# The router and the expert choice one step sooner, and the inverse roots of both norms as exp(-½·ln) on ScalarE

## The chip, the cores and the metric

The kernel runs on one core of a Trainium2 chip. The metric is device time in microseconds (us) of one execution, of which the median over several runs is given. The engines are TensorE (PE), VectorE (DVE), ScalarE (ACT), GpSimd (POOL) and the queue engine SyncE (SP). Each runs its own stream of instructions in order, and they wait for one another through semaphores.

## The reference

Input `x` and `ctx` are 8 batches x 256 tokens x 256 features. An mLSTM-like cross attention with 8 heads is added to `x`, then a mixture of 8 experts with two choices for each token:

```python
x = x + mlstm(layernorm(x), ctx, ctx, ...)      # per head: attention with a decay matrix and no softmax
#   h = (C / normalizer) @ v ; (h - mean) / sqrt(var + 1e-5) * ln_scale
x = x + ffn(layernorm(x), Wr, br, W1, b1, W2, b2)
#   (x - mean) / sqrt(var + 1e-5) are the rows that the router and the experts see
#   logits = rows @ Wr + br ; topv, topi = top_k(logits, 2) ; gates = softmax(topv)
#   rank   = running count of tokens of each expert ; keep rank < cap = 512
#   out[token] += gate * (gelu(rows @ W1 + b1) @ W2 + b2)
```

The two norms that matter here are that of `h` (mean and variance over 256 features) and that of the attended `x`, called x1 below.

## The kernel before

The work has three stages. First, all of `x` and `ctx` is loaded, normed and turned, and the gates are computed (up to 46 us). Second, a loop over 16 units of 128 tokens does the attention and everything up to the scatter of the normed rows into slots of the experts in HBM (46 to about 163 us). Third, the experts run one after the other, bound by TensorE. The change touches the second stage alone.

The second stage is a software pipeline written out by hand. There is one loop `for step in range(STEPS)` in the stream of every engine, with `STEPS = UNITS + 5 = 21`. `batch_at(step, lag)` gives batch b where `step = 2b + lag`, so each part of a batch of 256 tokens (two units) has its lag, and even lags fall in even steps. The order of the code within a step is the order in which the engine does it; nothing reorders it. In words, with the lag in brackets:

- VectorE: every step the product of scores and decay `cmat` (L831). Even steps: `earlier_keys` (2, L771), `slots_of` (6, L720 to L738: rank, slot and gates of the chosen experts), `heads_joined` (2, L781 to L802: divides the heads, takes mean and variance of `h`, raises `h_stats`). Odd steps: `x1_of` (3, L811 to L821: needs the inverse root `rs_h`, makes x1, raises `x1_stats`), `routing` (5, L745 to L762: logits, the top two, one-hot `sel`, running counts `before`, raises `picked`).
- GpSimd: `decayed_keys` (-3, L408). For lag 3, variance plus eps (L434), power -½ (L435), `nb_1` = -mean·root (L437). Scatter of lag 6, each batch four indirect DMAs (L420), and between its two halves the inverse root of `h` (lag 2, L445 and L446).
- ScalarE: `rowT` (5, L563), `oT_sb` (every step, L568), `row` (4, the normed rows, L574), `q_diag` (L508), `gexp` (6, the exponential for the gates, L549), `decay` (L555), `state` (0, L588), `o_sb` (1, L596).
- TensorE: attend (L1020), scores of the step (L956), the decay's logarithm for the next (L1006, L1009), `turn_back` (L1030), then the rank sums (6, L1046 and L1048), the router (5, L1055), the state (0, L1065), the turning of `row` (4, L1074), the state's product (1, L1081).

A batch therefore crosses the engines like this: `x1_stats` (VectorE) to the root and `nb_1` (GpSimd) to `row` (ScalarE) to the turn (TensorE) to `rowT` (ScalarE) to the router (TensorE) to `routing` (VectorE) to the rank sums (TensorE) and `gexp` (ScalarE) to `slots_of` (VectorE) to the scatter (GpSimd). When the last batch, b = 7, is scattered, SyncE loads the slots of the first expert and the third stage begins.

## Time and profile before

| | us |
|---|---|
| median of 3 runs (lowest, highest) | 374.29 (373.77, 374.59) |
| the profiled execution's own time | 373.96 |
| span of its trace | 372.2 |
| busy in the span: PE, DVE, ACT, POOL | 302.1, 237.4, 195.6, 202.8 |

The page divides the span in 40 slices of 9.3 us. These are its first three rows of engines and the granted clock of TensorE, in tenths of full speed:

```profile
PE   0696589898978762308999999999999999999970
...
DVE  6751757999888998403665676765667656675320
...
PEclk9999569999999996555999999999999999999995
```

Slices 5 to 16 are the loop: VectorE is at 7 to 9 tenths there. In slices 16 to 18 the last batch goes through alone and almost all stands still; from slice 19 on TensorE is full.

### The profile page before, as it was taken

Reading aid. Unit: us, or ns where it says so; the run is one execution under the profiler, and the core shown is the slowest. Engines: PE = TensorE matmul, PEld = TensorE weight load, DVE = VectorE, ACT = ScalarE, POOL = GpSimd, SP = SyncE. Lnnn points to the kernel's source line nnn. Section 1 sums busy time; section 2 is a strip of 40 time slices with the busy share of each in tenths; the row PEclk is TensorE's granted clock in tenths of the full one; section 3 lists DMA queues with packets and bytes.
Section 4 is the critical chain, followed back from the end, with each engine's and each line's share of the span. In section 5 each row is a group of like instructions: output and inputs, shape, how many; then the busy total and the mean of one; then the engine's idle time right before and its main releaser. Section 6 shows DMA issues by size and latency. Waiting matters only on the chain.

```text
span 372.2 us, 6391 instructions
## 1 busy us (share of the span) xinstructions
PE 302.1 (81%) x2161; PEld 255.8 (69%) x2161; DVE 237.4 (64%) x633; ACT 195.6 (53%) x373; POOL 202.8 (54%) x272
## 2 busy tenths in 40 slices
PE   0696589898978762308999999999999999999970
PEld 0564357676666641306999998999989999998960
DVE  6751757999888998403665676765667656675320
ACT  1346556674676530303666665666656566665500
POOL 3460621337655574652833584855948559485670
PEclk9999569999999996555999999999999999999995
DMA  6940292002202212726535543455534542000110
GB/s 194 352 157 2 72 341 69 30 30 86 87 30 69 76 66 80 232 71 236 169 87 178 163 150 123 141 168 170 154 123 143 157 160 75 21 23 14 50 56 14
DMA packets 34248, 43.00 MB, mean 116 GB/s; under 512 B 4354, under 2 KB 27600, under 8 KB 34088
## 3 DMA queue, kind: packets, MB, share of 16 engines
...
q8 instruction: 17, 0.28, 0.3%
q14 instruction: 15, 0.12, 0.1%
...
## 4 chain that ended last, share of the span: by engine, by line
PE 60%; DVE 15%; issue 6%; POOL 6%; DMA 5%; ACT 3%; SPq 1%; POOLq 0%; DVEq 0%; ACTq 0%
PE ps_s L1116 25%; PE ps_a L1133 11%; PE ps_f L1133 5%; PE ps_o L1133 5%; DMA x_all<-in_x_dram 3%; POOL slots L420 3%; DVE cmat L831 3%; PE ps_x L1095 2%; PE ps_a L1147 2%; DVE x_all L811 1%; PE ps_f L944 1%; PE ps_o L1020 1%; PE ps_s L956 1%; DVE stat L795 1%; ACT row L574 1%
## 5 line engine op out<-in xcount | busy, mean ns | idle before, releaser
L888 DVE TENSOR_TENSOR w_lo<-w_raw,w_hi 128x512 fp32r<-128x512 f32 x56 | 44.7, 798 | 57.3 <-ACT w_hi L622 57.2
L616 ACT ACTIVATE g_f<-ps_s,b_cols 128x512 f32<-128x512 f32 x64 | 44.1, 688 | 63.5 <-PE ps_s L1116 63.2
L895 DVE TENSOR_TENSOR g_lo<-g_f,g_hi 128x512 fp32r<-128x512 f32 x64 | 50.8, 794 | 5.1 <-ACT g_hi L626 5.1
L1116 PE MATMUL ps_s<-x_hi,w_hi 128*128 128x512 f32 x128 | 52.1, 407 | 0.7 <-DVE x_lo L852 0.7
L481 POOL DMA_INDIRECT out_dram<-res,token x32 | 33.7, 1052 | 33.2 <-DVE res L879 26.4
L1116 PE MATMUL ps_s<-x_hi,w_lo 128*128 128x512 f32 x128 | 51.3, 401 | 0.0
L1116 PE MATMUL ps_s<-x_lo,w_hi 128*128 128x512 f32 x128 | 51.3, 400 | 0.0
L471 POOL DMA_INDIRECT acc<-out_dram,token x32 | 34.0, 1063 | 27.3 <-DMA out_dram<-res,token 19.0
L420 POOL DMA_INDIRECT slots<-row,slot_i x32 | 32.5, 1017 | 29.8 <-DVE row L738 22.9
L626 ACT ACTIVATE g_hi<-g_f 128x512 fp32r<-128x512 f32 x64 | 39.8, 622 | 0.3
L622 ACT ACTIVATE w_hi<-w_raw 128x512 fp32r<-128x512 f32 x56 | 34.8, 622 | 0.0
L476 POOL TENSOR_TENSOR acc<-acc,bias_w 128x256 f32<-128x256 f32 x32 | 33.0, 1058 | 0.2
L1133 PE MATMUL ps_a<-w_lo,g_hi 128*128 128x256 f32 x112 | 31.7, 283 | 0.0
L1133 PE MATMUL ps_a<-w_hi,g_hi 128*128 128x256 f32 x112 | 31.6, 282 | 0.0
L1133 PE MATMUL ps_a<-w_hi,g_lo 128*128 128x256 f32 x112 | 31.6, 282 | 0.0
L461 POOL TENSOR_SCALAR bias_w<-b_b,gate_w 128x256 f32<-128x256 f32 x32 | 22.5, 716 | 14.5 <-DMA b_b<-in_L_ffn_b_dram 9.3
L1116 PEld LDWEIGHTS ps_s<-x_lo,w_hi 128*128 128x128 f32 x128 | 24.6, 192 | 5.8
L1116 PEld LDWEIGHTS ps_s<-x_hi,w_hi 128*128 128x128 f32 x128 | 24.8, 194 | 4.3 <-issue 1.1
L1116 PEld LDWEIGHTS ps_s<-x_hi,w_lo 128*128 128x128 f32 x128 | 24.7, 193 | 3.4
L831 DVE TENSOR_TENSOR cmat<-ps_s,decay 128x1024 f32<-128x1024 f32 x16 | 19.6, 1224 | 7.2 <-PE ps_s L956 6.2
L1133 PEld LDWEIGHTS ps_a<-w_hi,g_hi 128*128 128x128 f32 x112 | 21.1, 188 | 2.7
L1133 PEld LDWEIGHTS ps_a<-w_lo,g_hi 128*128 128x128 f32 x112 | 21.1, 188 | 2.1
...
## 6 DMA issues: line engine op xcount, KB each, us to landing
...
```

What stands on the lines that cost most here:

```text
L420: nc.gpsimd.indirect_dma_start(slots, bass.IndirectOffsetOnAxis(ap=slot_i[:, b % 2, c:c + 1], axis=0), row[:, b % ROWS, i, :], None, bound ...
L471: nc.gpsimd.indirect_dma_start(acc[:, t, :], None, out_rows, bass.IndirectOffsetOnAxis(ap=token[:, e % 3, t:t + 1], axis=0), bounds_check= ...
L476: nc.gpsimd.tensor_tensor(acc[:, t, :], acc[:, t, :], bias_w[:, t, :], ALU.add).then_inc(acc_ready, 1)
L481: nc.gpsimd.indirect_dma_start(out_rows, bass.IndirectOffsetOnAxis(ap=token[:, e % 3, t:t + 1], axis=0), res[:, t, :], None, bounds_check= ...
L616: nc.scalar.activation(g_f[:, g % 3, :], ps_s[:, (g % 2) * CAP:(g % 2 + 1) * CAP], ACT.Gelu, bias=b1_cols[:, g:g + 1]).then_inc(gelu_done, 1)
L622: nc.scalar.activation(w_hi[(e + 1) % 2][:, j, :], w_raw[:, j, :], ACT.Copy).then_inc(w_hi_ready, 1)
L626: nc.scalar.activation(g_hi[:, g % HJ, :], g_f[:, g % 3, :], ACT.Copy).then_inc(g_hi_ready, 1)
L831: nc.vector.tensor_tensor(cmat[:, u % 2, :], ps_s[:, :], decay[:, u % 2, :], ALU.mult).then_inc(c_ready, 1)
L888: nc.vector.tensor_tensor(w_lo[(e + 1) % 2][:, j, :], w_raw[:, j, :], w_hi[(e + 1) % 2][:, j, :].bitcast(F32), ALU.subtract).then_inc(w_lo ...
L895: nc.vector.tensor_tensor(g_lo[:, g % HJ, :], g_f[:, g % 3, :], g_hi[:, g % HJ, :].bitcast(F32), ALU.subtract).then_inc(g_lo_ready, 1)
L1116: last = mm(bank, a, b[:, s, k, :], start=(n == 0), stop=(n == 3 * KC - 1))
L1133: last = mm(out_bank(t), a[:, g % HJ, cols], b, start=(j == 0 and n == 0), stop=(j == HJ - 1 and n == 2))
```

## The change

Three things are done together.

First, the pipeline is shortened from 21 to 20 steps. The turning of `row` stays at lag 4 but moves ahead in TensorE's step; `rowT`, the router and `routing` go from lag 5 to lag 4; rank sums, `gexp`, `slots_of` and the scatter go from lag 6 to lag 5. `routing` now stands in even steps behind `heads_joined`, and `slots_of` in odd steps behind `x1_of`.

Second, both inverse roots are computed by ScalarE as exp(-½·ln(var + eps)), the eps as a bias from a small tile `ln_eps`; GpSimd keeps only `nb_1`.

Third, `picked` is raised as soon as `sel` stands, before the two running counts; the counts raise a new semaphore `counted`. The rank sums of the second half then add `sel` of the first half in one more product in place of the new count.

```diff
...
         eps_half = sb("eps_half", [P, LDG], F32, first)
+        ln_eps = sb("ln_eps", [P, 1], F32, first)
         gates = sb("gates", [P, NT, 2 * NH], F32, first)
...
         row_turned, rowT_ready = sem("row_turned"), sem("rowT_ready")
-        ranked = sem("ranked")
+        rs_1_ready = sem("rs_1_ready")
+        ranked, counted = sem("ranked"), sem("counted")
         router_done, picked, gexp_ready, placed = sem("router_done"), sem("picked"), sem("gexp_ready"), sem("placed")
...
         UNITS = NT
-        STEPS = UNITS + 5
+        STEPS = UNITS + 4
         NSMALL = 8
...
             nc.gpsimd.memset(eps_half[:, :], -0.5)
+            nc.gpsimd.memset(ln_eps[:, :], LN_EPS)
             link(nc.gpsimd.memset(ident[:, :], 0.0))
...
                 if (b := batch_at(step, 3)) is not None:
-                    pool.wait_ge(x1_stats, b + 1)
                     if b >= 1:
                         pool.wait_ge(row_ready, b)
-                    link(nc.gpsimd.tensor_scalar(rs_1[:, :], mv_1[:, :, 1], LN_EPS, None, ALU.add))
-                    link(nc.gpsimd.tensor_tensor(rs_1[:, :], rs_1[:, :], eps_half[:, 0:2], ALU.pow))
+                    pool.wait_ge(x1_stats, b + 1)
+                    pool.wait_ge(rs_1_ready, b + 1)
                     for i in range(2):
...
                     last.then_inc(x1_rstd, 1)
-                if step == UNITS + 1:
+                if (b := batch_at(step, 5)) is not None:
+                    scatter(b, [0] if step == UNITS - 1 else range(2))
+                if step == UNITS:
                     scatter(5, [1])
-                if (b := batch_at(step, 6)) is not None:
-                    scatter(b, [0])
-                if (b := batch_at(step, 2)) is not None:
-                    pool.wait_ge(h_stats, b + 1)
-                    link(nc.gpsimd.tensor_scalar(rs_h[:, :], mv_h[:, :, 1], LN_EPS, None, ALU.add))
-                    nc.gpsimd.tensor_tensor(rs_h[:, :], rs_h[:, :], eps_half[:, 0:2], ALU.pow).then_inc(h_rstd, 1)
-                if (b := batch_at(step, 6)) is not None and b != 5:
-                    scatter(b, [1])
...
+            act.wait_ge(consts, 2)
+            def inverse_root(rs, mv):
+                link(nc.scalar.activation(rs[:, :], mv[:, :, 1], ACT.Ln, bias=ln_eps[:, 0:1]))
+                return nc.scalar.activation(rs[:, :], rs[:, :], ACT.Exp, scale=-0.5)
             def pair_exp(b):
...
             for step in range(STEPS):
-                if (b := batch_at(step, 5)) is not None:
-                    act.wait_ge(row_turned, b + 1)
-                    if b >= 1:
-                        act.wait_ge(router_done, b)
-                    nc.scalar.activation(rowT[:, :, :], ps_r.rearrange("p (k s) -> p k s", k=KC), ACT.Copy).then_inc(rowT_ready, 1)
                 if 0 <= step - 1 < UNITS:
...
                     diag_queries(step + 1)
-                if (b := batch_at(step, 6)) is not None and b <= 5:
+                if (b := batch_at(step, 5)) is not None and b <= 5:
                     pair_exp(b)
...
                     decay_exp(step + 1)
+                if (b := batch_at(step, 4)) is not None:
+                    act.wait_ge(row_turned, b + 1)
+                    if b >= 1:
+                        act.wait_ge(router_done, b)
+                    nc.scalar.activation(rowT[:, :, :], ps_r.rearrange("p (k s) -> p k s", k=KC), ACT.Copy).then_inc(rowT_ready, 1)
                 if (b := batch_at(step, 0)) is not None:
...
                                          ).then_inc(o_taken[0], 1)
-                if (b := batch_at(step, 5)) is not None and b >= 6:
+                if (b := batch_at(step, 2)) is not None:
+                    act.wait_ge(h_stats, b + 1)
+                    inverse_root(rs_h, mv_h).then_inc(h_rstd, 1)
+                if (b := batch_at(step, 3)) is not None:
+                    act.wait_ge(x1_stats, b + 1)
+                    inverse_root(rs_1, mv_1).then_inc(rs_1_ready, 1)
+                if (b := batch_at(step, 4)) is not None and b >= 6:
                     pair_exp(b)
...
                     dve.wait_ge(ranked, b)
-                link(nc.vector.tensor_tensor(sel[:, :, :], hot[:, b % 2, :, 0, :], hot[:, b % 2, :, 1, :], ALU.add))
+                nc.vector.tensor_tensor(sel[:, :, :], hot[:, b % 2, :, 0, :], hot[:, b % 2, :, 1, :], ALU.add).then_inc(picked, 1)
+                dve.wait_ge(picked, b + 1)
                 link(nc.vector.tensor_tensor(before[:, 2 * b + 1, :], before[:, 2 * b, :], sel[:, 0, :], ALU.add))
                 nc.vector.tensor_tensor(before[:, 2 * b + 2, :], before[:, 2 * b + 1, :], sel[:, 1, :], ALU.add
-                                        ).then_inc(picked, 1)
+                                        ).then_inc(counted, 1)
...
                     earlier_keys(b)
-                if (b := batch_at(step, 6)) is not None:
-                    slots_of(b)
                 if (b := batch_at(step, 2)) is not None:
...
                 if (b := batch_at(step, 5)) is not None:
+                    slots_of(b)
+                if (b := batch_at(step, 4)) is not None:
                     routing(b)
...
                     turn_back(step - 1)
-                if (b := batch_at(step, 6)) is not None:
+                if (b := batch_at(step, 4)) is not None:
+                    pe.wait_ge(row_ready, b + 1)
+                    if b >= 1:
+                        pe.wait_ge(hot_ranked, b)
+                    for k in range(KC):
+                        for i in range(2):
+                            last = nc.tensor.transpose(ps_r[:, (2 * k + i) * P:(2 * k + i + 1) * P],
+                                                       row[:, b % ROWS, i, k * P:(k + 1) * P], ident[:, :])
+                    last.then_inc(row_turned, 1)
+                if (b := batch_at(step, 5)) is not None:
                     pe.wait_ge(picked, b + 1)
+                    if b >= 1:
+                        pe.wait_ge(counted, b)
                     for i in range(2):
-                        mm(ps_r[:, 64 + i * E:64 + (i + 1) * E], stri[:, :], sel[:, i, :], start=True, stop=False,
-                           skip_group_check=True)
-                        last = mm(ps_r[:, 64 + i * E:64 + (i + 1) * E], ones_b[:, :], before[:, 2 * b + i, :], start=False,
-                                  stop=True, skip_group_check=True)
+                        at = ps_r[:, 64 + i * E:64 + (i + 1) * E]
+                        mm(at, stri[:, :], sel[:, i, :], start=True, stop=False, skip_group_check=True)
+                        if i == 1:
+                            mm(at, ones_b[:, :], sel[:, 0, :], start=False, stop=False, skip_group_check=True)
+                        last = mm(at, ones_b[:, :], before[:, 2 * b, :], start=False, stop=True, skip_group_check=True)
                     last.then_inc(ranked, 1)
-                if (b := batch_at(step, 5)) is not None:
-                    pe.wait_ge(rowT_ready, b + 1)
-                    for i in range(2):
-                        for k in range(KC):
-                            last = mm(ps_r[:, i * E:(i + 1) * E], rowT[:, k, i * P:(i + 1) * P], wr_sb[:, k, :],
-                                      start=(k == 0), stop=(k == KC - 1), skip_group_check=True)
-                    last.then_inc(router_done, 1)
                 if (b := batch_at(step, 0)) is not None:
...
                 if (b := batch_at(step, 4)) is not None:
-                    pe.wait_ge(row_ready, b + 1)
-                    if b >= 1:
-                        pe.wait_ge(hot_ranked, b)
-                    for k in range(KC):
-                        for i in range(2):
-                            last = nc.tensor.transpose(ps_r[:, (2 * k + i) * P:(2 * k + i + 1) * P],
-                                                       row[:, b % ROWS, i, k * P:(k + 1) * P], ident[:, :])
-                    last.then_inc(row_turned, 1)
+                    pe.wait_ge(rowT_ready, b + 1)
+                    for i in range(2):
+                        for k in range(KC):
+                            last = mm(ps_r[:, i * E:(i + 1) * E], rowT[:, k, i * P:(i + 1) * P], wr_sb[:, k, :],
+                                      start=(k == 0), stop=(k == KC - 1), skip_group_check=True)
+                    last.then_inc(router_done, 1)
                 if (b := batch_at(step, 1)) is not None:
```

What stands in a row on ScalarE in the middle of the loop, for one batch of two steps, before:

```order
L568 ACTIVATE oT_sb<-ps_o 128x512
L574 ACTIVATE row<-x_all,nb,rs 128x256 x2
L508 ACTIVATE q_diag<-xcT,q_side 128x2x128 x2
L549 ACTIVATE gexp<-gdiff 128x2
L555 ACTIVATE decay<-ps_a 128x1024
L588 ACTIVATE state<-ps_f 32x2x33 x4
L563 ACTIVATE rowT<-ps_x 128x512
L568 ACTIVATE oT_sb<-ps_o 128x512
L508 ACTIVATE q_diag<-xcT,q_side 128x2x128 x2
L555 ACTIVATE decay<-ps_a 128x1024
L596 ACTIVATE o_sb<-ps_x 128x264
```

And now:

```order
L547 ACTIVATE rs<-mv,ln_eps 128x2
L548 ACTIVATE rs<-rs 128x2
L566 ACTIVATE oT_sb<-ps_o 128x512
L572 ACTIVATE row<-x_all,nb,rs 128x256 x2
L504 ACTIVATE q_diag<-xcT,q_side 128x2x128 x2
L558 ACTIVATE decay<-ps_a 128x1024
L585 ACTIVATE rowT<-ps_x 128x512
L591 ACTIVATE state<-ps_f 32x2x33 x4
L547 ACTIVATE rs_h<-mv_h,ln_eps 128x2
L548 ACTIVATE rs_h<-rs_h 128x2
L566 ACTIVATE oT_sb<-ps_o 128x512
L504 ACTIVATE q_diag<-xcT,q_side 128x2x128 x2
```

`rowT` has moved ahead of `state` and stands for the batch whose `row` was made three instructions earlier. Two pairs of small instructions (`rs`, `rs_h`) stand ahead of the two copies `oT_sb`. `gexp` is now in the odd step, behind the last row shown.

TensorE at the router in the last full even step before the end (`ps_x<-ident,row` turns the rows, `wr_sb` is the router, `ps_o` attends, `ps_s` are the scores, `ps_f` is the state), before:

```order
L1030 MATMUL ps_x<-ident,oT_sb 128x128 x4
L1046 MATMUL ps_x<-sel,stri 128x8
L1048 MATMUL ps_x<-before,ones_b 128x8
L1046 MATMUL ps_x<-sel,stri 128x8
L1048 MATMUL ps_x<-before,ones_b 128x8
L1065 MATMUL ps_f<-v_aug,kdec 128x132 x2
L1074 MATMUL ps_x<-ident,row 128x128 x4
L1020 MATMUL ps_o<-cmat,v_aug 64x128 x8
L956 MATMUL ps_s<-q_diag,xcT 128x256 x4
L1030 MATMUL ps_x<-ident,oT_sb 128x128 x4
L1055 MATMUL ps_x<-wr_sb,rowT 128x8 x4
```

And now:

```order
L1040 MATMUL ps_x<-ident,oT_sb 128x128 x4
L1059 MATMUL ps_x<-ident,row 128x128 x4
L1080 MATMUL ps_f<-v_aug,kdec 128x132 x2
L1087 MATMUL ps_x<-wr_sb,rowT 128x8 x4
L1030 MATMUL ps_o<-cmat,v_aug 64x128 x8
L966 MATMUL ps_s<-q_diag,xcT 128x256 x4
```

The turn and the router of one batch now stand in one step, and the next attend and scores stand behind the router.

VectorE ahead of `x1_of` of the last batch (`h_sb` is the end of `heads_joined`, `x_all` the start of `x1_of`), before:

```order
L802 SCALAR_TENSOR_TENSOR h_sb<-h_sb,mv_h,lns 128x256 x2
L811 SCALAR_TENSOR_TENSOR x_all<-h_sb,rs_h,x_all 128x256 x2
L816 BN_STATS stat<-x_all 128x6 x2
L821 BN_AGGR mv<-stat 128x2 x2
L745 TENSOR_TENSOR logits<-ps_x,br_b 128x16
```

And now:

```order
L812 SCALAR_TENSOR_TENSOR h_sb<-h_sb,mv_h,lns 128x256 x2
L754 TENSOR_TENSOR logits<-ps_x,br_b 128x16
L757 MAX top<-logits 128x8 x2
L760 MAX_INDEX topi<-top,logits 128x8 x2
L761 TENSOR_TENSOR gdiff<-top 128x2
L763 CAST topf<-topi 128x4
L764 TENSOR_TENSOR hot<-iota_e,topf 128x32
L769 TENSOR_TENSOR sel<-hot 128x16
L771 TENSOR_TENSOR before<-before,sel 128x8
L772 TENSOR_TENSOR before<-before,sel 128x8
L821 SCALAR_TENSOR_TENSOR x_all<-h_sb,rs_h,x_all 128x256 x2
```

The whole `routing` of batch 6 has moved from behind `x1_of` of batch 7 to ahead of it.

## Rows read from the trace of the kernel before

**Rows 1.** windows: us, busy us (instructions) by engine, PE clock, DMA share, GB/s
```profile
122.15:133.80 11.65, 9.61 (x95) 7.46 (x94) 10.85 (x43) 5.93 (x15) 6.67 (x11) 1.00 0.20 66
```

**Rows 2.** timeline, VectorE, the product of scores and decay: start us, duration us
```profile
85.78 1.22 DVE L831 TENSOR_TENSOR cmat<-ps_s,decay 128x1024 f32<-128x1024 f32 x1
...
98.07 1.22 DVE L831 TENSOR_TENSOR cmat<-ps_s,decay 128x1024 f32<-128x1024 f32 x1
...
110.16 1.22 DVE L831 TENSOR_TENSOR cmat<-ps_s,decay 128x1024 f32<-128x1024 f32 x1
...
122.16 1.23 DVE L831 TENSOR_TENSOR cmat<-ps_s,decay 128x1024 f32<-128x1024 f32 x1
```

**Rows 3.** timeline, VectorE, one batch: in brackets idle before and releaser
```profile
100.90 0.25 DVE L821 BATCH_NORM_AGGREGATE mv<-stat 128x2 f32<-128x6 f32 x2
...
101.07 0.14 DVE L745 TENSOR_TENSOR logits<-ps_x,br_b 128x16 f32<-128x16 f32 x1
...
102.87 1.23 DVE L831 TENSOR_TENSOR cmat<-ps_s,decay 128x1024 f32<-128x1024 f32 x1
...
105.56 0.17 DVE L734 TENSOR_SCALAR gdiff<-gexp 128x2 f32<-128x2 f32 x1 [0.35 <-ACT gexp L549]
```

**Rows 4.** timeline, VectorE, first instruction of three parts of an even step
```profile
80.07 0.42 DVE L771 TENSOR_TENSOR f_sb<-ps_f,qfac 128x264 f32<-128x264 f32 x1
...
80.41 0.19 DVE L720 TENSOR_TENSOR hotrank<-hot,ps_x 128x32 f32<-128x32 f32 x1
...
81.81 0.43 DVE L781 TENSOR_TENSOR o_sb<-ps_x,f_sb 128x264 f32<-128x264 f32 x1
```

**Rows 5.** lines, ScalarE, 73.7 to 134 us: busy us, mean ns | idle before
```profile
L555 ACT ACTIVATE decay<-ps_a 128x1024 f32<-128x1024 f32 x10 | 10.1, 1010 | 0.4 <-PE ps_a L1009 0.4
...
L508 ACT ACTIVATE q_diag<-xcT,q_side 128x256 f32<-128x256 f32 x20 | 9.0, 500 | 0.0
...
L574 ACT ACTIVATE row<-x_all,nb,rs 128x256 f32<-128x256 f32 x10 | 5.5, 592 | 10.0 <-POOL nb L437 10.0
...
L563 ACT ACTIVATE rowT<-ps_x 128x512 f32<-128x512 f32 x6 | 3.6, 597 | 0.1
...
L549 ACT ACTIVATE gexp<-gdiff 128x2 f32<-128x2 f32 x5 | 0.9, 187 | 0.0
```

**Rows 6.** timeline, TensorE: router, attend, scores
```profile
85.21 0.96 PE L1055 MATMUL ps_x<-wr_sb,rowT 128*128 128x8 f32 x8
...
87.06 1.09 PE L1020 MATMUL ps_o<-cmat,v_aug 128*64 128x128 f32 x16 [0.34 <-DVE cmat L831]
...
88.08 1.14 PE L956 MATMUL ps_s<-q_diag,xcT 64*128 64x256 f32 x8
```

**Rows 7.** timeline, GpSimd's decayed keys and VectorE's small difference, two batches
```profile
89.20 0.63 POOL L408 TENSOR_TENSOR kdec<-c_all,kfac 128x256 f32<-128x256 f32 x1
...
89.52 0.35 DVE L752 TENSOR_TENSOR gdiff<-top 128x2 f32<-128x2 f32 x1
...
101.81 0.14 DVE L752 TENSOR_TENSOR gdiff<-top 128x2 f32<-128x2 f32 x1
```

**Rows 8.** timeline, ScalarE, the one logarithm of the kernel before
```profile
35.99 0.31 ACT L534 ACTIVATE fabs<-fabs 128x128 f32<-128x128 f32 x1
```

**Rows 9.** timeline, the last unit's turn and the last batch, all engines
```profile
136.88 0.66 PE L1030 MATMUL ps_x<-ident,oT_sb 128*128 128x128 f32 x4 [0.70 <-ACT oT_sb L568]
...
145.14 0.89 DVE L811 SCALAR_TENSOR_TENSOR x_all<-h_sb,rs_h,x_all 128x256 f32<-128x256 f32 x2 [0.68 <-POOL rs_h L446]
...
146.86 0.25 DVE L821 BATCH_NORM_AGGREGATE mv<-stat 128x2 f32<-128x6 f32 x2
...
148.32 0.53 POOL L437 TENSOR_SCALAR nb<-mv,rs 128x1 f32<-128x1 f32 x2
...
149.02 1.07 ACT L574 ACTIVATE row<-x_all,nb,rs 128x256 f32<-128x256 f32 x2
...
156.11 0.19 DVE L720 TENSOR_TENSOR hotrank<-hot,ps_x 128x32 f32<-128x32 f32 x1 [0.36 <-PE ps_x L1048]
```

## The prediction

> **What bounds the kernel now.** I read four views in this order: the busy time in stretches, the order of time on VectorE, the groups of instructions on ScalarE, and the order of time of the last batch. In the last batch's stretch of the loop VectorE is busy 10.85 of 11.65 us, and TensorE, ScalarE and GpSimd have 9.61, 5.93 and 6.67 [rows 1]. The missing 0.8 us are the short gaps between instructions that depend on one another, so 11.65 us is what VectorE needs for a batch of two steps. The reader should see in the starts of the odd-step products [rows 2] that the three batches before took longer: 12.29, 12.09 and 12.00. That is 0.64 + 0.44 + 0.35 = 1.43 us over the floor. Most of it is one wait: the reciprocal of the gates waits for ScalarE's exponential, 0.35 us in the middle one [rows 3]. `gexp` stands behind `row` and `q_diag` in its queue, and `row` waits for GpSimd's root; 0.2 of the first batch's 0.64 is something else, a small difference of 0.35 instead of 0.14 us beside `decayed_keys` [rows 7]. Behind the loop the last batch passes alone through all engines, and there every link counts in full.
>
> Below, S is the start of the product `cmat` of an odd step. Next to it: `x1_stats` at S + 3.08 (100.90 + 0.25 - 98.07), end of `x1_of` at S + 3.00 to the next instruction, `routing` 1.80 (101.07 to 102.87) [rows 2, 3], `earlier_keys` 0.34, `slots_of` 1.40 [rows 4].
>
> **The wait on gexp goes: -1.43 us.** The exponential is now asked for as soon as `sel` stands in an even step, and its reader `slots_of` comes a product and an `x1_of` later, over 3 us. VectorE's instructions are the same in number and kind, so a batch costs 11.65 again if nothing new is late.
>
> **What could be late: the router now ends a long chain in one batch.** TensorE has attend and scores behind the router, and the next odd product needs those scores. From S: 3.08 for the statistics; logarithm and exponential 0.50 (below); `nb_1` 0.53 [rows 9]; two `row` 1.07 [rows 9]; two `q_diag` 1.00, `decay` 1.01, `rowT` 0.60 [rows 5]; router 0.96, attend 1.02 to the scores, scores 1.14 [rows 6]. This is 10.9, with six handovers of some 0.07 us it is 11.3. It is needed at S + 11.65. Neighbours on one engine overlap (a pair of `row` takes 1.07, not 2 x 0.59), so the true sum is nearer 10.8. The margin is 0.35 to 0.9 us: small, but there. `routing` needs the router at 11.65 - 1.80 = S + 9.85; the same sum without attend and scores gives at most 9.2. Ahead of the first routing the earlier steps are shorter and the margin is used up; I put 0.1 us for it (0 to 0.3).
>
> **The roots on ScalarE.** `gexp`, the same kind and nearly the same size, takes 0.19 us [rows 5]. The logarithm has a bias read from a tile: `row` with two such operands takes 592 ns, `q_diag` of the same size with one 500 [rows 5], so one is worth 0.09, and I take 0.28 for it; bounds are 0.19 (without) and 0.31 (the 128 x 128 logarithm) [rows 8]. With the gap between the two it is 0.50. In the loop both pairs have ScalarE's idle time as cover: 5.93 busy of 11.65, and 1.0 more fits. In the queue, `rs` stands ahead of the next `oT_sb`, so that copy cannot start before S + 3.6; the turn behind it is asked for by `heads_joined` at S + 3.00 + 1.40 + 1.23 + 0.34 = S + 5.9 (the even product's 1.23 included), and has finished by 3.6 + 0.60 + 0.66 = S + 4.9 [rows 5, 9]. In step 16 there is no product, and it is asked for at S + 4.74: 0.1 us late, once (0 to 0.3).
>
> **What moves ahead of the last batch: +1.80 - 0.68.** `routing` of batch 6 now stands ahead of `x1_of` of batch 7, 1.80 us [rows 3]. Before, VectorE stood idle there for 0.68 us until GpSimd's root came [rows 9]; now the root is ready long before, and the routing fills that gap. So of the 1.43 won in the loop, 1.12 is given back.
>
> **GpSimd: +0.3.** It loses two powers and two additions for each batch and gains nothing; the four scatters now run in one piece, and `decayed_keys` of three batches (5 to 7) stands right behind them, at about the time of `routing`. One such meeting cost 0.2 and another nothing [rows 7]. I take 0.1 each; the bounds are 0 and the 0.63 of the whole instruction.
> The Trainium skill (SBUF — State Buffer, section Who interferes with whom) says that a VectorE instruction with two SBUF inputs contends with a GpSimd instruction that reads SBUF. By that rule, the 0.35 beside 0.14 is no accident, and it may return with every batch.
>
> **The last batch.** Before, from the end of the statistics (147.11) to the first `row` (149.02) are 1.91 us [rows 9]. Now: 0.28 + 0.19 + 0.53 and three handovers of 0.07 (0.02 to 0.17, the last being what lies between `nb_1` and `row`), 1.21. Gain 0.70 (0.4 to 0.9). Router, turn and `rowT` follow as before. Behind the routing, the rank sums now run beside the two counts, so most of VectorE's 0.36 idle ahead of `hotrank` [rows 9] goes: -0.34; the one extra product is tiny. The scatter's four DMAs, the load of the slots and all of the third stage shift with it, unchanged. Adding `ln_eps` at the start lies under the load of `x`.
>
> **The sum.** -1.43 + 1.80 - 0.68 + 0.3 + 0.1 + 0.1 - 0.70 - 0.34 = -0.85 us. The profiled execution took 373.96, so it would be 373.1; the median of the runs is 0.33 above it, and there the sum gives 374.29 - 0.85 = 373.4.
>
> **Rivals.**
> - *Another wait takes the place of gexp's.* VectorE stays at 12.0 to 12.3 a batch, the tail gains alone: -0.85 + 1.43 = +0.6, 374.9. For it: ScalarE's queue now waits for VectorE's statistics twice a batch, and the margin of the chain can be as small as 0.35. Against: both waits end before anything is asked for.
> - *All small losses stay out.* No meeting with `decayed_keys`, nothing late in step 16 or at the first routing, roots at their lower bound: -0.85 - 0.3 - 0.2 - 0.2 = -1.5, 372.8. For it: each of these is at or near nothing in the rows.
> - *Slower: the chain is longer than a batch.* The place is TensorE, which waits for `rowT` in order, with attend and scores behind. The odd product waits for its scores in every one of some six batches. If the handovers take 0.17 instead of 0.07 (0.6 more) and nothing overlaps, the chain is near 12.0, 0.35 over: 6 x 0.35 = 2.1, in all +1.25, 375.5. It decides from 0.15 over. Against: instructions do overlap.
> - *Slower: GpSimd blocks the routing.* Three times the whole 0.63 instead of 0.1: +1.6, in all +0.75, 375.0. The trace has one case of 0.2 and one of nothing [rows 7]. Beside it stands the Trainium skill's rule above (SBUF — State Buffer), of which this would be the worst case.
> - *The change does not do what it says.* If logarithm and exponential did not share a table, each root would hold two table loads. By the Trainium skill (ScalarE: Activation LUTs, What ACT_TABLE_LOAD costs), a load takes 1.28 us, which by an estimate from that page would make the kernel slower by 10 us or more. The kernel asks at its start for the one set that has both, and in the order of instructions no load stands in the loop.
>
> **How the numbers follow.** A measurement of this kernel can tell about 0.2%, 0.75 us, from no change. Forecast 0.58, its own range 372.9 to 374.0; losses stay out 0.12; another wait 0.16; chain too long 0.09; GpSimd blocks 0.04; table 0.01. Of the forecast's share some 0.37 lies beyond 0.75 us, which with the second gives 0.49 for faster. The rest of the forecast and nearly all of "another wait" give 0.37 for the same, and 0.14 is slower. The likeliest is 373.4; the range is 372.5 to 375.0, which reaches up to the case of another wait and leaves out the long chain.
>
> **What would show it.** Right: odd products 11.7 us apart for all batches, no wait of the gates' sum for `gexp`; `x1_of` of batch 7 starts within 0.5 of 145.14 with a routing directly ahead of it; from its statistics to the first `row` 1.2 us; `hotrank` of the last batch right behind the counts. Wrong: VectorE idle ahead of odd products until scores (the chain), ahead of `o_sb` until the turn, or a `gdiff` of several tenths in three batches (GpSimd). If the products are 11.7 apart and the time is still 374.3, the loss is between the last product and the first scatter.

## The result and the profile after

The changed kernel is slower. Its median is 380.56 us (376.41 to 386.06, 8 runs) against 374.32 of the kernel before (372.94 to 374.78); the ratio is 1.0131, with a 95% interval of 1.0091 to 1.0171. The prediction was 373.4, in a range of 372.5 to 375.0. It was wrong in sign and by seven microseconds.

Three of the eight executions, the profiled one (385.63) among them, are counted as being in a slower state, and the ratio is that of the other five; the first experiment profiles the same kernel in an execution outside that state (381.38) and finds the same pattern.

The first row to look at is that of TensorE's granted clock, in tenths, over the 40 slices of the page (9.6 us each). Here it is with TensorE's and VectorE's busy tenths:

```profile
PE   0796588899899896232999999999999999999970
...
DVE  6752748859879778730655666575766657665420
...
PEclk9998579869779679555899999999999999999995
```

Before, the clock's row has nine times 9 in a row from its seventh slice on, which is the loop. Now there are notches in that stretch (8 6, 7 7 and 6 7). Windows over the loop place them (columns as in [rows 1]):

```profile
53.00:73.00 20.00, 17.01 (x167) 12.25 (x163) 14.93 (x33) 13.50 (x31) 1.93 (x4) 1.00 0.31 94
73.00:84.00 11.00, 11.00 (x73) 8.68 (x73) 7.15 (x35) 4.33 (x13) 0.73 (x3) 0.53 0.07 24
84.00:100.00 16.00, 13.81 (x133) 10.45 (x131) 13.79 (x50) 11.88 (x28) 6.94 (x9) 1.00 0.17 60
100.00:112.00 12.00, 11.76 (x79) 9.36 (x79) 8.42 (x37) 5.27 (x17) 4.46 (x7) 0.57 0.16 57
112.00:127.00 15.00, 13.27 (x127) 9.77 (x123) 13.57 (x48) 10.63 (x26) 5.68 (x8) 1.00 0.16 55
127.00:140.00 13.00, 12.16 (x81) 9.46 (x82) 8.89 (x39) 6.28 (x19) 4.14 (x6) 0.61 0.18 62
```

Three times the granted clock goes from 1.00 to about 0.5, that is from 2.4 to 1.2 GHz, for about ten microseconds. In the first of those stretches TensorE is full (11.00 of 11.00) and VectorE, which bounds the loop, is not (7.15 of 11.00); the other two are alike. The order of time on TensorE shows what stood before the first of them (in brackets: idle before, and who ended it):

```profile
69.62 0.60 PE L1040 MATMUL ps_x<-ident,oT_sb 128*128 128x128 f32 x4
...
70.76 0.65 PE L1059 MATMUL ps_x<-ident,row 128*128 128x128 f32 x4 [0.55 <-ACT row L572]
...
72.95 1.44 PE L1087 MATMUL ps_x<-wr_sb,rowT 128*128 128x8 f32 x8 [1.08 <-ACT rowT L585]
...
74.32 1.98 PE L1030 MATMUL ps_o<-cmat,v_aug 128*64 128x128 f32 x16
...
76.23 2.08 PE L966 MATMUL ps_s<-q_diag,xcT 64*128 64x256 f32 x8
```

TensorE stops twice, 0.55 us for `row` and 1.08 for `rowT`. Then router, attend and scores take 1.44, 1.98 and 2.08 instead of the 0.96, 1.09 and 1.14 of [rows 6]. The two later falls have the same pair ahead of them (0.57 and 0.91 at 98 to 101 us, 0.56 and 0.91 at 125 to 128). VectorE pays for it, and the chain that my forecast put at 10.9 to 11.3 us becomes some 2.3 longer (the first product below is that of an even step, the second that of the next odd one):

```profile
68.74 1.23 DVE L841 TENSOR_TENSOR cmat<-ps_s,decay 128x1024 f32<-128x1024 f32 x1 [0.40 <-PE ps_s L966]
...
78.36 1.22 DVE L841 TENSOR_TENSOR cmat<-ps_s,decay 128x1024 f32<-128x1024 f32 x1 [1.97 <-PE ps_s L966]
```

In all, the products of 66 to 150 us wait for their scores 11.5 us in seven cases. The even-step products start at 68.74, 85.12, 96.94, 112.41, 124.55 and 140.01: the batches take 16.4, 11.8, 15.5, 12.1 and 15.5 us. A slow batch and a quick one take turns. While TensorE runs at half its clock it has hardly a stop; the clock comes back, one quick batch follows, and ahead of the next router the stops are there again. How much of an execution is spent at half the clock is a likely reason for a spread of ten microseconds among its runs; the first experiment has numbers for it.

Behind `x1_of` of the last batch the forecast was met. These are the rows that answer to [rows 9]:

```profile
158.88 0.88 DVE L821 SCALAR_TENSOR_TENSOR x_all<-h_sb,rs_h,x_all 128x256 f32<-128x256 f32 x2
...
160.58 0.25 DVE L831 BATCH_NORM_AGGREGATE mv<-stat 128x2 f32<-128x6 f32 x2
...
160.86 0.29 ACT L547 ACTIVATE rs<-mv,ln_eps 128x2 f32<-128x2 f32 x1 [2.05 <-DVE mv L831]
...
161.19 0.20 ACT L548 ACTIVATE rs<-rs 128x2 f32<-128x2 f32 x1
...
161.59 0.49 POOL L439 TENSOR_SCALAR nb<-mv,rs 128x1 f32<-128x1 f32 x2 [3.69 <-ACT rs L548]
...
162.11 1.09 ACT L572 ACTIVATE row<-x_all,nb,rs 128x256 f32<-128x256 f32 x2 [0.72 <-POOL nb L439]
...
168.85 0.19 DVE L729 TENSOR_TENSOR hotrank<-hot,ps_x 128x32 f32<-128x32 f32 x1
```

From the end of the statistics (160.83) to the first `row` are 1.28 us, where there were 1.91. `hotrank` follows its predecessor with no idle in brackets.

To see where the time goes, I split every profiled execution at the same five places: the starts of the products `cmat` of steps 1, 5 and 15, of `x1_of` of batch 7, and of the first `x_lo` of the third stage. All times in us; "to the end" is from `x_lo` to the end of the span.

| kernel | cmat 1 to 5 | cmat 5 to 15 | to x1_of(7) | to x_lo | to the end |
|---|---|---|---|---|---|
| before | 19.55 | 59.69 | 11.33 | 24.68 | 202.4 |
| changed | 23.70 | 69.06 | 11.46 | 23.56 | 201.5 |
| changed, again | 22.34 | 65.65 | 10.75 | 23.24 | 201.7 |
| roots only | 19.74 | 68.03 | 11.74 | 24.91 | 201.7 |
| order only | 24.29 | 65.59 | 11.45 | 23.68 | 202.7 |
| fillers | 21.49 | 59.83 | 11.92 | 23.56 | 201.7 |
| fillers in the loop | 21.48 | 59.57 | 11.05 | 23.68 | 202.5 |
| router behind | 22.35 | 59.86 | 11.05 | 23.23 | 202.6 |
| rowT first | 21.57 | 59.50 | 11.47 | 23.64 | 202.8 |
| both | 22.23 | 59.55 | 11.06 | 23.12 | 202.4 |
| early release only | 19.56 | 59.78 | 11.34 | 24.21 | 202.6 |
| fillers in before | 19.56 | 59.69 | 11.33 | 25.00 | 202.7 |
| last root | 19.66 | 59.83 | 11.34 | 23.89 | 201.9 |
| gexp first | 19.56 | 58.48 | 11.12 | 24.00 | 202.2 |

The loss of the changed kernel stands in the two columns of the loop, +4.2 and +9.4 in its first profile and +2.8 and +6.0 in its second (the first column with the 1.80 of the earlier first routing in it), and not in the later ones. Two things outside these columns move between executions without order: `cmat` 1 starts anywhere between 53.27 and 56.80 us, and what lies behind `x_lo` takes 201.5 to 202.8 us.

### The profile page after: what moved, and what is told of

The parts are those of the page before. It is cut to its first block, busy times and chain, and to the rows that moved or that the text cites. A ratio compares the mean times of both kernels' runs of the same rounds, so it can differ in the third digit from the quotient of the medians.

```text
span 383.9 us, 6416 instructions
## 1 busy us (share of the span) xinstructions
PE 317.5 (83%) x2169; PEld 267.0 (70%) x2169; DVE 235.8 (61%) x633; ACT 202.9 (53%) x405; POOL 186.7 (49%) x241
## 4 chain that ended last, share of the span: by engine, by line
PE 68%; DVE 12%; issue 5%; DMA 5%; ACT 4%; POOL 2%; SPq 1%; POOLq 0%; DVEq 0%; ACTq 0%
PE ps_s L1129 24%; PE ps_a L1146 10%; PE ps_f L1146 5%; PE ps_o L1146 5%; PE ps_o L1030 3%; PE ps_s L966 3%; DMA x_all<-in_x_dram 3%; DVE cmat L841 2%; PE ps_x L1087 2%; PE ps_x L1108 2%; PE ps_a L1160 1%; PE ps_a L1016 1%; PE ps_a L1019 1%; PE ps_f L954 1%; DVE x_all L821 1%
## 5 line engine op out<-in xcount | busy, mean ns | idle before, releaser
L898 DVE TENSOR_TENSOR w_lo<-w_raw,w_hi 128x512 fp32r<-128x512 f32 x56 | 43.9, 785 | 58.7 <-ACT w_hi L631 58.6
L905 DVE TENSOR_TENSOR g_lo<-g_f,g_hi 128x512 fp32r<-128x512 f32 x64 | 49.9, 779 | 5.1 <-ACT g_hi L635 5.1
L467 POOL DMA_INDIRECT acc<-out_dram,token x32 | 36.6, 1143 | 29.4 <-DMA out_dram<-res,token 21.2
L457 POOL TENSOR_SCALAR bias_w<-b_b,gate_w 128x256 f32<-128x256 f32 x32 | 24.4, 776 | 13.6 <-DMA b_b<-in_L_ffn_b_dram 10.3
L439 POOL TENSOR_SCALAR nb<-mv,rs 128x1 f32<-128x1 f32 x16 | 4.0, 262 | 54.9 <-ACT rs L548 54.9
L472 POOL TENSOR_TENSOR acc<-acc,bias_w 128x256 f32<-128x256 f32 x32 | 28.9, 931 | 0.8 <-DMA acc<-out_dram,token 0.6
L1030 PE MATMUL ps_o<-cmat,v_aug 128*64 128x128 f32 x256 | 22.5, 332 | 2.5 <-DVE cmat L841 2.5
```

What stands on the lines that cost most here:

```text
L467: nc.gpsimd.indirect_dma_start(acc[:, t, :], None, out_rows, bass.IndirectOffsetOnAxis(ap=token[:, e % 3, t:t + 1], axis=0), bounds_check= ...
L472: nc.gpsimd.tensor_tensor(acc[:, t, :], acc[:, t, :], bias_w[:, t, :], ALU.add).then_inc(acc_ready, 1)
L898: nc.vector.tensor_tensor(w_lo[(e + 1) % 2][:, j, :], w_raw[:, j, :], w_hi[(e + 1) % 2][:, j, :].bitcast(F32), ALU.subtract).then_inc(w_lo ...
L905: nc.vector.tensor_tensor(g_lo[:, g % HJ, :], g_f[:, g % 3, :], g_hi[:, g % HJ, :].bitcast(F32), ALU.subtract).then_inc(g_lo_ready, 1)
L1030: last = mm(ps_o[at:at + OW, col:col + P], v_aug[:, u, h * DV:h * DV + OW], cmat[:, u % 2, place(h):place(h) + P], start=True, stop=True, ...
```

## The experiments

### The same kernel again, and its two halves

The theory: the stops of TensorE ahead of router and attend bring its clock down, and the order of the steps makes them. The rival: the roots, on ScalarE, make them. Three kernels on one chip: the changed kernel as it is; the kernel before with the roots alone on ScalarE (first diff, ScalarE's step); the changed order with the roots on GpSimd, as they were (second diff, and the same for `rs_h`).

```diff
+                if (b := batch_at(step, 2)) is not None:
+                    act.wait_ge(h_stats, b + 1)
+                    inverse_root(rs_h, mv_h).then_inc(h_rstd, 1)
+                if (b := batch_at(step, 3)) is not None:
+                    act.wait_ge(x1_stats, b + 1)
+                    inverse_root(rs_1, mv_1).then_inc(rs_1_ready, 1)
```

```diff
-                    pool.wait_ge(rs_1_ready, b + 1)
+                    link(nc.gpsimd.tensor_scalar(rs_1[:, :], mv_1[:, :, 1], LN_EPS, None, ALU.add))
+                    link(nc.gpsimd.tensor_tensor(rs_1[:, :], rs_1[:, :], eps_half[:, 0:2], ALU.pow))
```

The changed kernel again. Expected:

> The changed kernel once more, for a second profile and more times. Theory A (TensorE's clock): in every stretch of the loop in which the granted clock is 0.5 a batch of two steps takes some 15.5 us, otherwise about 11.8; the time of an execution follows the number of such stretches, so it varies between 376 and 386 us from one to the next (three stretches in the first profile), and its best is near 373 to 376. Theory B (the chain from the statistics to the next scores is too long in itself): each batch is equally long, near 12.5 us, with the clock at 1.00, and the times agree within 0.3%.

Measured: 380.9 us (379.43 to 386.03), ratio 1.0163 [1.0136, 1.0191]. The windows of its profiled execution, columns as above:

```profile
70.00:76.00 6.00, 4.22 (x43) 3.60 (x44) 5.44 (x15) 5.29 (x15) 1.31 (x3) 1.00 0.08 24
76.00:84.00 8.00, 7.67 (x56) 5.88 (x55) 5.68 (x29) 3.27 (x9) 0.79 (x3) 0.57 0.10 33
84.00:98.00 14.00, 12.30 (x123) 9.43 (x123) 12.20 (x45) 9.91 (x25) 5.33 (x8) 1.00 0.17 59
...
100.00:112.00 12.00, 11.57 (x78) 9.36 (x79) 8.27 (x37) 5.27 (x17) 4.34 (x6) 0.57 0.16 57
112.00:136.00 24.00, 20.92 (x213) 16.12 (x212) 22.09 (x83) 16.32 (x42) 8.83 (x11) 1.00 0.20 68
```

The first two falls come in the same batches as in the first profile (the first at 76 instead of 73); the third comes a batch later, at 141. It is the pattern of the kernel, not of one execution. The first fall lasts about 7 us here and the last under 4, and this execution is 4.25 us shorter than the first. Each execution also has a mean granted clock. Over the fourteen of this kernel the long ones have the lower clock, though not without exception: 0.902 at 376.41 us, 0.893 at 381.38, 0.881 at 386.06. That agrees with Theory A's reading of the spread.

The roots only. Expected:

> The kernel before with the inverse roots on ScalarE alone; order of the steps as before. Theory A: TensorE has no longer wait than before, the clock stays at 1.00 in the loop, the wait for gexp shrinks, the roots of the last batch save 0.6: 372.5 to 373.9, and the times agree within 0.3%. Rival (the roots themselves do the harm, since ScalarE now waits in order for VectorE's statistics twice a batch): 377 or more.

Measured: 383.02 us (380.39 to 385.88), ratio 1.0252 [1.0212, 1.0292]. My expectation missed: half of the change, which adds no work to VectorE or TensorE, is worse than the whole. The waits of 56 to 145 us (us in total, times, longest), the order of time and two windows say why:

```profile
ACT rs_h L549 <- DVE mv_h L809: 14.9, 7, 2.8
PE ps_x L1041 <- ACT oT_sb L573: 10.5, 7, 2.8
DVE cmat L842 <- PE ps_s L967: 9.3, 5, 3.0
```

```profile
84.33 0.30 ACT L549 ACTIVATE rs_h<-mv_h,ln_eps 128x2 f32<-128x2 f32 x1 [2.67 <-DVE mv_h L809]
...
84.89 0.60 ACT L568 ACTIVATE rowT<-ps_x 128x512 f32<-128x512 f32 x1
...
85.38 0.59 ACT L573 ACTIVATE oT_sb<-ps_o 128x512 f32<-128x512 f32 x1
...
86.02 0.83 PE L1041 MATMUL ps_x<-ident,oT_sb 128*128 128x128 f32 x4 [1.74 <-ACT oT_sb L573]
```

```profile
84.00:86.00 2.00, 0.29 (x1) 0.00 (x0) 1.90 (x6) 1.61 (x5) 1.69 (x2) 1.00 0.37 133
86.00:90.00 4.00, 3.98 (x22) 3.74 (x24) 3.79 (x18) 2.45 (x6) 2.31 (x5) 0.55 0.38 134
```

The logarithm of `rs_h` waits up to 2.8 us for VectorE's statistics, at the head of ScalarE's queue. `rowT` and `oT_sb` stand behind it, and TensorE behind them: it is busy 0.29 of the two microseconds from 84, and has half its clock from 86. No run held the clock in this kernel, so how much of its loss is the clock's is not shown; in the one batch of its loop with such a stop (1.81) and no fall, the odd products are 12.47 us apart, and in the three with a fall 13.46 to 15.11.

The order only. Expected:

> The changed kernel with both roots back on GpSimd; the steps in the new order. Theory A: TensorE waits for rowT ahead of the router even longer (the power is later by 0.6), so the clock falls at least as often as with the change: 378 to 388 and a wide spread. Rival (the roots do the harm): 373 to 375 with a narrow spread.

Measured: 384.71 us (383.37 to 385.36), ratio 1.0291 [1.0266, 1.0316]. Inside the expected range, though the spread is narrow. The same stops are there without any root on ScalarE, the first of them longer, since GpSimd's root comes later:

```profile
71.72 0.66 PE L1058 MATMUL ps_x<-ident,row 128*128 128x128 f32 x4 [1.01 <-ACT row L577]
...
73.90 1.68 PE L1086 MATMUL ps_x<-wr_sb,rowT 128*128 128x8 f32 x8 [1.07 <-ACT rowT L590]
```

So either half alone is slower than the kernel before, with stops of TensorE in different places and a fall of the clock behind them. The rival that blames the roots for the changed kernel is out: the order alone loses as much and more. The roots' own stop, ahead of `oT_sb`, is one of the old order: there `slots_of` (1.40 us, [rows 4]) stands ahead of the statistics that `rs_h` waits for. In the changed kernel it does not, and the longest such wait is 1.4 us.

### Holding the clock with work that nobody reads

The changed kernel with four products of 512 columns, whose results nobody reads, ahead of the wait for `rowT`.

```diff
                 if (b := batch_at(step, 4)) is not None:
+                    for _ in range(4):
+                        mm(ps_o[:, :], identb[:, :], mask[:, :], start=True, stop=True, skip_group_check=True)
                     pe.wait_ge(rowT_ready, b + 1)
```

> The changed kernel with four products of 512 columns (0.2 us each at the full clock), whose results nobody reads, on TensorE ahead of its wait for rowT, where it stood idle for 0.9 to 1.1 us. Every wait and the whole order are as in the changed kernel. Theory A: the clock stays at 1.00 from 52 to 150 us, a batch takes 11.7 to 12.0, and the time falls to 373 to 374 with a narrow spread. Theory B (chain too long in itself): nothing gained, or slower by the fillers' time, 380 or more. If the clock still falls, the idle time ahead of the turn of row (0.55) is enough for it.

Measured: 375.46 us (373.85 to 377.49, 12 runs), ratio 1.0042 [1.0015, 1.0068]. Work was added to TensorE, and 5 us are gone, though not the 7 or 8 that were expected. The clock is 1.00 from 54 to 141 us, no product waits for its scores from 76 to 136, and the even-step products stand 11.8 to 12.3 apart. The order is that of the changed kernel, and every wait of its chain is still asked for, so this shows the cause: it is not the length of the chain as such but the clock at which TensorE runs it. Behind the loop the fillers cost time, 11.92 instead of 11.33 in the third column. So I left them out there (`range(4 if step < UNITS else 0)`):

> As the kernel with four products for nobody ahead of the wait for rowT, but only in steps below 16, so that the last two batches are as in the changed kernel. The routing of batch 6 waited 1.2 us there for the router behind them. Theory A: the clock as there (1.00 up to 138 us), and 0.5 to 1.2 us less: 374.3 to 375.0 beside its 375.5. Theory B: no difference to 380.

Measured: 375.24 us (373.26 to 377.03, 10 runs), ratio 1.0035 [1.001, 1.0061]: 0.2 less by the medians, where 0.5 to 1.2 were expected; the third column has 11.05. The one window over the loop reads

```profile
53.00:141.00 88.00, 77.60 (x738) 57.36 (x746) 79.26 (x288) 59.07 (x147) 28.61 (x41) 1.00 0.18 60
```

The fillers' control is the kernel before with the same four products ahead of the wait for the state product, in even steps from step 4 on:

> The kernel before with four unused bf16 products of 512 columns (some 0.9 us of TensorE) ahead of the wait for the state product in the even steps from step 4 on: a control for the fillers, whose results nobody reads. Theory (the fillers help the changed kernel only by holding the clock, which is held anyway here, and cost what TensorE's queue is late): 374.3 to 375.5, clock 1.00 in the loop, batches of 11.9 to 12.3. Rival (the fillers help for another reason, such as an earlier rise of the clock at the start of the loop or in its tail): faster than before by 0.5 or more, with a row of the windows that shows the clock up earlier.

Measured: 374.41 us (372.87 to 376.84, 12 runs), ratio 1.0011 [0.9988, 1.0035]: nothing. The loop's two columns are 19.56 and 59.69, as before to a hundredth. Where the clock is up already, fillers neither help nor harm.

### Taking the stops away by order

Two other ways to shorten the stops, each one block moved in the changed kernel. The first diff is TensorE's router, taken from ahead of attend and put behind attend and scores of the next step; the second puts ScalarE's `rowT` ahead of `decay`. A third kernel has both.

```diff
                     scores(step)
+                if (b := batch_at(step, 5)) is not None:
+                    pe.wait_ge(rowT_ready, b + 1)
+                    for i in range(2):
+                        for k in range(KC):
+                            last = mm(ps_r[:, i * E:(i + 1) * E], rowT[:, k, i * P:(i + 1) * P], wr_sb[:, k, :],
+                                      start=(k == 0), stop=(k == KC - 1), skip_group_check=True)
+                    last.then_inc(router_done, 1)
```

```diff
-                if step + 1 < UNITS:
-                    decay_exp(step + 1)
                 if (b := batch_at(step, 4)) is not None:
                     act.wait_ge(row_turned, b + 1)
                     if b >= 1:
                         act.wait_ge(router_done, b)
                     nc.scalar.activation(rowT[:, :, :], ps_r.rearrange("p (k s) -> p k s", k=KC), ACT.Copy).then_inc(rowT_ready, 1)
+                if step + 1 < UNITS:
+                    decay_exp(step + 1)
```

> The changed kernel with one edit on TensorE: the router of a batch stands behind attend and scores of the next step instead of ahead of them, so that the wait for rowT is covered by 2.1 us of products. Theory A (clock): no stop of 0.9 to 1.1 us ahead of the router, the clock stays at 1.00 in the loop, batches of 11.7 to 12.1, time 373.0 to 374.5 with a narrow spread. Theory B (chain too long in itself): the scores no longer hang on rowT, so it too says about 373 to 375, but it would not say that the clock stays up; the granted clock decides between them. If the routing then waits for the router by more than 0.3 a batch, the time is near 376.

Measured: 376.13 us (375.2 to 377.52, 8 runs), ratio 1.0055 [1.0032, 1.0078]. The expectation of 373.0 to 374.5 and of a clock that stays up missed. Two falls remain, at 90 to 94 and from 138 on. The first has no long stop right ahead of it:

```profile
88.00:90.00 2.00, 1.76 (x17) 1.36 (x17) 1.71 (x12) 1.50 (x4) 1.61 (x2) 1.00 0.37 133
90.00:92.00 2.00, 1.48 (x11) 1.17 (x13) 1.90 (x5) 1.40 (x3) 0.00 (x0) 0.62 0.02 4
```

Between the turn of `row` at 84.04, which waited 0.56, and the fall, TensorE's stops are 0.16 and 0.35 us.

> The changed kernel with one edit on ScalarE: rowT ahead of decay, so that TensorE's stop ahead of the router shrinks from 1.0 to about 0.1 us, while its stop ahead of the turn of row (0.55) stays. Theory A: the clock stays at 1.00 nearly always, 373 to 376. If the falls come from the two stops together and not from their sum's length, some falls remain and the spread is over 1%. Theory B: the chain is 0.9 shorter, so it says 373 to 375 too, in all executions alike.

Measured: 375.05 us (373.14 to 376.99, 12 runs), ratio 1.0018 [0.9997, 1.0039], no different from before. The clock is 1.00 from 57 to 141. In each batch one wait of about 0.56 us ahead of the turn of `row` is left of the pair, and the clock does not fall behind it. Two lines moved on ScalarE undo nearly all of the loss.

> Both edits: the router behind the scores and rowT ahead of decay. Theory A: the clock stays at 1.00, 372.8 to 374.0, the narrowest spread of the three. If it is not below the router behind the scores alone, the routing never waited for rowT.

Measured: 375.72 us (373.74 to 378.97, 12 runs), ratio 1.0068 [1.0036, 1.0099]: no better than either, above the expected 372.8 to 374.0, and with the widest spread of the three at a clock of 1.00 in its profile, which stays unexplained. So with the clock held in the profile, by whatever means, the change brings nothing: its kernels are at 375.0 to 375.7, where I had expected 373.4.

### Where the forecast gain of 0.85 went

With the fillers in the loop, the table's row differs from before by +1.93, -0.12, -0.28 and -1.00 us: +0.53 in all. The first is the earlier first routing (1.80, forecast). The second is where my -1.43 should stand. VectorE's order of time in the kernel with the fillers in the loop has no wait for `gexp` any more, but it has this, in one batch, with GpSimd's row between:

```profile
92.33 0.42 DVE L781 TENSOR_TENSOR f_sb<-ps_f,qfac 128x264 f32<-128x264 f32 x1
92.78 0.43 DVE L791 TENSOR_TENSOR o_sb<-ps_x,f_sb 128x264 f32<-128x264 f32 x1
...
97.19 0.64 POOL L411 TENSOR_TENSOR kdec<-c_all,kfac 128x256 f32<-128x256 f32 x1
...
97.53 0.32 DVE L761 TENSOR_TENSOR gdiff<-top 128x2 f32<-128x2 f32 x1
```

`gdiff` takes 0.39, 0.32 and 0.32 in three batches beside `decayed_keys`, instead of 0.14: +0.61 in all. And `f_sb` is now followed at once by `o_sb`, which reads it; before, `hotrank` stood between them, 0.34 behind `f_sb` [rows 4], and `o_sb` close behind `slots_of`. By such starts a batch of VectorE is made of these pieces: before 0.34 + 1.40 (from `hotrank` to `o_sb`), now 0.45; in the odd step before 0.17 + 1.80 (routing), now 0.17 + 1.42 (`slots_of`); in the even step now 1.80 more. That is 0.45 + 1.42 + 1.80 = 3.67 instead of 0.34 + 1.40 + 1.80 = 3.54, so +0.13 for a batch and 0.65 for five. The sum is -1.43 + 0.61 + 0.65 = -0.17; measured are -0.12 with fillers and -0.19 with `rowT` first.

### What the change was for, without its order

Three kernels take single parts into the kernel before. The early release of the rank sums alone:

> The kernel before with one edit: TensorE's rank sums are released by the sum of the chosen experts instead of by the second count, and take one more small product. Theory (TensorE's clock is what made the changed kernel slow; this edit stands in no path to the scores): the clock stays at 1.00 from some 55 to 141 us, the odd products stay 12.0 to 12.3 apart, and only VectorE's wait of 0.36 ahead of the last hotrank shrinks, so 0.3 less than before: 373.7 to 374.4. Rival (any edit of TensorE's order shifts the clock in the loop): a fall to 0.50 is seen, and the time is 376 or more.

Measured: 374.1 us (372.68 to 375.77, 12 runs), ratio 1.0003 [0.9975, 1.0031]; from `x1_of` of batch 7 to `x_lo` 24.21 instead of 24.68. The clock stays up in the loop: this edit of TensorE's order does no harm. The next kernel is that one with the root of the last batch, and of it alone, on ScalarE:

```diff
-                    link(nc.gpsimd.tensor_scalar(rs_1[:, :], mv_1[:, :, 1], LN_EPS, None, ALU.add))
-                    link(nc.gpsimd.tensor_tensor(rs_1[:, :], rs_1[:, :], eps_half[:, 0:2], ALU.pow))
+                    if b < NBATCH - 1:
+                        link(nc.gpsimd.tensor_scalar(rs_1[:, :], mv_1[:, :, 1], LN_EPS, None, ALU.add))
+                        link(nc.gpsimd.tensor_tensor(rs_1[:, :], rs_1[:, :], eps_half[:, 0:2], ALU.pow))
+                    else:
+                        pool.wait_ge(rs_1_ready, 1)
...
+                if batch_at(step, 3) == NBATCH - 1:
+                    act.wait_ge(row_ready, NBATCH - 1)
+                    act.wait_ge(x1_stats, NBATCH)
+                    inverse_root(rs_1, mv_1).then_inc(rs_1_ready, 1)
```

> The kernel before with the early release of the rank sums, and the inverse root of the last batch alone on ScalarE; in the loop both roots stay on GpSimd and the router stays where it was. Theory (the tail's gain of the change was real, 1.1 of the 1.12 seen, and only the moves inside the loop cost the clock): from the last statistics to the first row 1.2 to 1.3 instead of 1.91, hotrank right behind the counts, loop as before: 0.70 + 0.34 less, 373.0 to 373.6. Rival (the tail's gain is lost again in the third stage, which waits for something else, such as the load of the weights): the tail is shorter by 1.0 in the rows and the time the same as before.

Measured: 373.37 us (372.58 to 375.03, 12 runs), ratio 0.9997 [0.9976, 1.0019]: by the interval not told from before. In the rows, `x1_of(7)` to `x_lo` is 23.89, 0.79 less. From the statistics to the first `row` are 1.52 us, not 1.2 to 1.3, because `gexp` of the batch ahead stands in front of `row` in ScalarE's queue, and VectorE's `sel`, which releases it, comes only at about the time at which `nb` is done:

```profile
148.59 0.50 POOL L443 TENSOR_SCALAR nb<-mv,rs 128x1 f32<-128x1 f32 x2 [2.88 <-ACT rs L558]
149.18 0.20 ACT L562 ACTIVATE gexp<-gdiff 128x2 f32<-128x2 f32 x1 [0.79 <-DVE sel L777]
149.29 1.08 ACT L587 ACTIVATE row<-x_all,nb,rs 128x256 f32<-128x256 f32 x2
```

Last, that kernel with ScalarE's exponential of the gates moved ahead of `row`, two lines:

```diff
+                if (b := batch_at(step, 6)) is not None and b <= 5:
+                    pair_exp(b)
                 if (b := batch_at(step, 4)) is not None:
                     act.wait_ge(x1_rstd, b + 1)
...
-                if (b := batch_at(step, 6)) is not None and b <= 5:
-                    pair_exp(b)
```

> The kernel of the last root, and in the loop ScalarE's exponential of the gates ahead of row instead of behind row and q_diag: the loop's gain of the change by itself, with no instruction moved on TensorE or VectorE. Theory (VectorE's wait for gexp is 0.2 to 0.35 in each of some four batches, and row 0.2 later harms nobody): the odd products stand 11.7 to 11.9 apart, 1.0 to 1.4 less again: 371.8 to 372.6. Rival A (the batch is not bound by VectorE alone, and something else, GpSimd beside it or the scores, takes the place of the wait, as the variants with the clock held suggest with their 11.9 to 12.0): no gain over the last root's, 373.0 to 373.6. Rival B (row later makes TensorE stop and the clock falls): 376 or more.

Measured: 372.81 us (370.23 to 373.85, 12 runs), ratio 0.9969 [0.9946, 0.9992]: 0.3% faster than the kernel before, by an interval that just leaves out 1, and a little above the 371.8 to 372.6 expected. Its odd products start at

```profile
99.28 1.23 DVE L849 TENSOR_TENSOR cmat<-ps_s,decay 128x1024 f32<-128x1024 f32 x1
...
110.96 1.22 DVE L849 TENSOR_TENSOR cmat<-ps_s,decay 128x1024 f32<-128x1024 f32 x1
...
134.29 1.22 DVE L849 TENSOR_TENSOR cmat<-ps_s,decay 128x1024 f32<-128x1024 f32 x1
```

with one more at 122.64 between the last two: 11.68, 11.68 and 11.65 apart, where [rows 2] has 12.09 and 12.00. The stretch from `cmat` 5 to 15 is 58.48, 1.21 less than before. The wait for `gexp` was worth nearly what I said in the rows, 1.21 of 1.43, and needed neither a shorter pipeline nor a root on ScalarE in the loop. By the medians of the last two kernels it is less, 0.56 (373.37 to 372.81).

## Why the prediction was wrong, point by point

- **The step that failed is "What could be late".** Its sum of 10.9 to 11.3 us against 11.65 took router, attend and scores at 0.96, 1.02 and 1.14, rows of a kernel whose TensorE has a granted clock of 1.00. That the new order leaves this clock alone was assumed without a word. It does not: the stops of 0.55 and 1.08 us that the new order puts ahead of the router were followed by 0.50, where the three take 1.44, 1.98 and 2.08. The chain is then 13.3 to 13.7 us; over the first fall the odd products are 13.10 apart (65.26 to 78.36). With the clock held, the margin of 0.35 to 0.9 us did exist: from step 5 on no product waits for its scores in the kernels with `rowT` first or with fillers in the loop.
- **The rival "the chain is longer than a batch"** named the right place (TensorE waits for `rowT` in order, with attend and scores behind) and the right sign that VectorE would wait for scores, but priced it at 0.35 us for a batch and 2.1 in all. One fall costs 3.4 to 4.6 us, and two or three of them happen. Its chance of 0.09 rested on handovers, which did not decide it.
- **The roots on ScalarE.** The pair takes 0.53 us from start to end (0.29, 0.20 and the gap), 0.50 forecast. The cover by ScalarE's idle time held in the changed kernel as far as the runs show: with the roots back on GpSimd it is slower still, 384.71. But I followed only `rs` in the queue, and not `rs_h`, whose cover depends on the order of VectorE: in the kernel before, its wait holds `rowT` and `oT_sb` for up to 2.8 us, and the roots alone cost 8.7 us by the medians (383.02 against 374.28).
- **The wait on gexp, -1.43.** It went in every variant with the new order, and is worth 1.21 in the rows where nothing else is moved in the loop. In the changed order +0.65 stands against it that I had not in the sum: "a batch costs 11.65 again, since the instructions are the same in number and kind" overlooked that the order itself costs when a reader follows its writer at once.
- **GpSimd, +0.3.** With the clock held the meetings with `decayed_keys` happened, three of them, 0.18 to 0.25 each: +0.61, twice the term, inside its bounds. The Trainium skill (SBUF — State Buffer, section Who interferes with whom) says that a VectorE instruction with two SBUF inputs contends with a GpSimd instruction that reads SBUF, and the trace agrees: 0.32 to 0.39 beside `kdec`, 0.14 without.
- **Ahead of the last batch, +1.80 - 0.68 + 0.1.** The first came. Of the second little did: 0.28 less with fillers, 0.14 more with `rowT` first. With `rowT` first the turn of step 16 was late by 0.45 instead of 0.1. The routing of batch 6 started 0.29 (fillers) and 0.42 (`rowT` first) behind VectorE's own work, 0.46 behind the end of a router that takes 1.88 at half clock.
- **The last batch, -0.70 - 0.34.** 1.12 in the changed kernel, 1.00 to 1.04 with fillers or `rowT` first. Right.
- **The table loads** did not come: the logarithm and the exponential stand 0.04 us apart.

So the terms that were read from durations held within a few tenths, and together they would have made it +0.5 instead of -0.85. The other five or six microseconds are one assumption about the clock.

What exactly makes the clock fall stays open; no run here isolates it. The length of a stop alone does not decide it: the kernel before stands still longer in one piece, in four batches, and its clock is 1.00 from 54 to 140 us:

```profile
92.42 0.69 PE L1065 MATMUL ps_f<-v_aug,kdec 128*128 128x132 f32 x4 [1.34 <-DVE f_sb L771]
```

The pair of stops alone does not either. In the second profile of the changed kernel it stands ahead of the router at 127.85 too (0.56 and 0.91 us), and the clock stays at 1.00 until 141; and with the router behind the scores the clock fell at 90 with no such pair right ahead of it. Nor does the busy time of TensorE tell the cases apart. These are four microseconds with the order alone, 1.83 of them busy, at a clock that stays at 1.00,

```profile
98.00:100.00 2.00, 0.91 (x8) 0.65 (x7) 1.97 (x5) 1.44 (x4) 1.59 (x3) 1.00 0.00 0
100.00:102.00 2.00, 0.92 (x9) 0.73 (x7) 1.75 (x7) 1.98 (x6) 1.39 (x3) 1.00 0.26 96
```

and these the ones of the changed kernel into its first fall, 2.38 of them busy:

```profile
70.00:72.00 2.00, 1.33 (x10) 0.91 (x8) 1.75 (x6) 2.00 (x5) 0.04 (x1) 1.00 0.01 3
72.00:74.00 2.00, 1.05 (x7) 1.05 (x8) 1.90 (x7) 1.90 (x7) 0.77 (x1) 0.86 0.00 0
```

What the runs do show is that with the new order the clock falls in the loop, that filling its stop ahead of the router or shortening it takes the falls away, and what they cost. It also stays open what moves the start of the loop by up to 3.5 us between executions, and with it how much of a difference between single executions is the kernel's: the columns of the table, up to `x_lo`, give -0.53 and -2.09 us for the last two kernels, their medians -0.98 and -1.54.
